# Output projection, residual and LayerNorm of the next tile placed between the feed-forward chunks of this tile

**Profile.** One profiled execution on the slowest core, in us unless ns is written; L12 is line 12 of the kernel. 1 busy time (PEld: TensorE's weight loads), 2 busy tenths in 40 slices (PEclk: granted clock), 3 DMA queues, 4 the chain that ended last, 5 costly groups with the idle time before them and its releaser, 6 DMA issues. The chain is left out here.

```text
span 3415.8 us, 41706 instructions
## 1 busy us (share of the span) xinstructions
PE 3130.5 (92%) x16138; PEld 2036.1 (60%) x16138; DVE 1772.4 (52%) x2373; ACT 1228.9 (36%) x2305; POOL 1943.8 (57%) x896
## 2 busy tenths in 40 slices
PE   7978997999999986978999999999967599999999
PEld 6867885455555545754444444444346488888887
DVE  4526554666666635758777777777449311111110
ACT  2112220455555552222666666666622211111111
POOL 3114333677777776644888888888866443222232
PEclk9979997999999998996999999999988799999999
DMA  5535546444444405535242424242047521111110
GB/s 203 174 123 173 197 148 162 93 100 100 100 100 100 100 17 179 206 140 129 59 91 59 91 58 92 57 93 54 10 140 282 206 74 50 50 50 50 50 47 15
DMA packets 211604, 360.66 MB, mean 106 GB/s; under 512 B 16312, under 2 KB 92600, under 8 KB 207312
## 3 DMA queue, kind: packets, MB, share of 16 engines
q1 hardware_dynamic: 211408, 358.01, 36.5%
HBM read 214.20 MB, written 142.61 MB: 104 GB/s over the span
## 5 line engine op out<-in xcount | busy, mean ns | idle before, releaser
L940 POOL TENSOR_TENSOR e_probs<-e_probs 128x2048 f32<-128x2048 f32 x160 | 733.4, 4585 | 173.1 <-ACT e_probs L1049 168.4
L1049 ACT ACTIVATE e_probs<-e_st 128x512 f32<-128x512 f32 x1024 | 554.2, 598 | 404.0 <-PE e_st L1103 394.1
L975 DVE TENSOR_REDUCE e_neg_max<-e_nat 128x1 f32<-128x1024 f32 x512 | 602.1, 1218 | 146.3 <-PE e_nat L1081 141.3
L940 POOL TENSOR_TENSOR b_probs<-b_probs 128x1536 f32<-128x1536 f32 (+1 forms) x144 | 446.8, 3103 | 224.3 <-ACT b_probs L1049 214.5
L1049 ACT ACTIVATE b_probs<-b_st 128x512 f32<-128x512 f32 (+3 forms) x768 | 350.4, 490 | 386.2 <-PE b_st L1107 298.3
L975 DVE TENSOR_REDUCE b_neg_max<-b_nat 128x1 f32<-128x128 f32 (+7 forms) x512 | 364.7, 751 | 181.2 <-PE b_nat L1085 178.6
L1301 POOL TENSOR_TENSOR m_hid_lo<-m_hid,m_hid_hi 128x512 fp32r<-128x512 f32 x128 | 165.2, 1290 | 463.2 <-DVE m_hid_hi L1322 463.2
L1103 PE MATMUL e_st<-e_qs,e_ks 99*128 99x512 f32 x1024 | 387.1, 428 | 4.3 <-ACT e_probs L1049 2.9
L1081 PE MATMUL e_nat<-e_ks,e_qs 96*128 96x512 f32 x1024 | 343.2, 424 | 39.5 <-DVE e_neg_max L975 27.9
L1322 DVE CAST m_hid_hi<-m_hid 128x512 fp32r<-128x512 f32 x128 | 58.5, 457 | 600.4 <-ACT m_hid L1274 600.4
L1103 PEld LDWEIGHTS e_st<-e_qs,e_ks 99*128 99x128 f32 x1024 | 174.2, 188 | 257.3 <-ACT e_probs L1049 201.1
(11 more groups left out here) (197 smaller groups left out, 5313.2 us busy)
## 6 DMA issues: line engine op xcount, KB each, us to landing
b_qs<-sq_hi SPq DMA_DIRECT2D x30, 512.0 KB, 6.6
b_ks<-sk_hi SPq DMA_DIRECT2D x30, 512.0 KB, 14.1
e_qs<-cq_hi SPq DMA_DIRECT2D x30, 512.0 KB, 6.7
e_ks<-ck_hi SPq DMA_DIRECT2D x30, 512.0 KB, 14.4
d_x<-in_ctx SPq DMA_DIRECT2D x8, 1024.0 KB, 6.1
ck_hi<-d_part_hi SPq DMA_DIRECT2D x32, 256.0 KB, 6.2
ck_lo<-d_part_lo SPq DMA_DIRECT2D x32, 256.0 KB, 6.1
cv<-d_tok_out SPq DMA_DIRECT2D x32, 256.0 KB, 5.1
```

The costliest lines, as they stand in the source:

```text
L940: pool.tensor_tensor(into, into, probs[:, home(n, k), :, first:TOK], ALU.add).then_inc(added, 1)
L975: dve.tensor_reduce(neg_max[:, u:u + 1], nat[:, bank_of[u]:bank_of[u] + banks, 0:keys // banks], AX.XY, ALU.max, negate=True).then_inc(max ...
L1049: act.activation(probs[:, home(n, k), j, first:TOK], st_ps[:, bank_at("scores", blk), first:TOK], ACT.Exp).then_inc(exped, 1)
```

**Timings so far.**

| | us |
|---|---|
| median of three executions | 3414.98 (3411.88 to 3415.19) |
| the profiled execution | 3417.59, span 3415.8 |
| TensorE busy (PE) | 3130.5, 92% |
| VectorE busy (DVE) | 1772.4, 52% |
| GpSimd busy (POOL) | 1943.8, 57% |
| ScalarE busy (ACT) | 1228.9, 36% |
| mean granted TensorE clock | 0.953 of full |

**Task.**

```python
tgt = tgt + _mha_cross(x, memory, ca_in_w, ca_in_b, ca_out_w, ca_out_b)
    # ends with: out @ out_w.T + out_b
x = _layernorm(tgt, n3_g, n3_b)
ff = jax.nn.relu(x @ ff_w1.T + ff_b1) @ ff_w2.T + ff_b2
return tgt + ff
```

**Modification.** The f_ call of `projection_stage` and `mlp_stage` are replaced by one stage, `tail_stage`. It does output projection, residual, LayerNorm and transposition of tile 0, and then the feed-forward of all tiles; between the chunks of tile i it does the same steps for tile i+1 (loaded o split at chunks 0 to 3, projection at chunks 5 to 8, normalising at 11 and 12, transposes around the last two chunks). The sum x and the transposed parts stay in SBUF, so that x2, xt_hi and xt_lo are no longer in DRAM. Raw values lie in the memory of their low parts, which are formed in place. The hidden ring has 2 buffers in place of 4; the PSUM banks for hidden chunks, projections and transposes are one ring of 4. Weights are loaded straight to their place, 8 pieces in flight. The memory of the earlier stages, all but the identity, is freed before the stage. Lines that were removed are left out of this diff where they are those of `mlp_stage` above.

```diff
@@ -1170,193 +1171,381 @@
         sem.clear()
-def mlp_stage(nc, xt_hi, xt_lo, x_src, w1, b1, w2, b2, out):
+def tail_stage(nc, ident, o_src, ow, o_b, x_src, ln_g, ln_b, w1, b1, w2, b2, out):
     NC = FF // P
...
+    LAG, BANKS, HIDS = 2, 4, 2
+    AHEAD = 3
     with ExitStack() as ctx:
...
+        homes = {"": -(-nc.sbuf_base // 64) * 64}
+        def sb(name, shape, dt=F32, over=None):
+            homes[name] = homes[over or ""]
+            if over is None:
+                homes[""] += -(-4 * math.prod(shape[1:]) // 32) * 32
+            return nc.alloc_sbuf_tensor_at("m_" + name, shape, dt, offset=homes[name])
         sem = Semaphores(nc, ctx, "m_")
         w1_hi = sb("w1_hi", [P, NC, KC, P], F32R)
         w1_lo = sb("w1_lo", [P, NC, KC, P], F32R)
         w2_hi = sb("w2_hi", [P, NC, D], F32R)
         w2_lo = sb("w2_lo", [P, NC, D], F32R)
...
+        w1_raw = sb("w1_raw", [P, NC, KC, P], over="w1_lo")
+        w2_raw = sb("w2_raw", [P, NC, D], over="w2_lo")
+        ow_hi = sb("ow_hi", [P, KC, D], F32R)
+        ow_lo = sb("ow_lo", [P, KC, D], F32R)
+        ow_raw = sb("ow_raw", [P, KC, D], over="ow_lo")
+        o_hi = sb("o_hi", [P, KC, TOK], F32R)
+        o_lo = sb("o_lo", [P, KC, TOK], F32R)
+        o = sb("o", [P, KC, TOK], over="o_lo")
+        xn = sb("xn", [P, SUB, D], over="o_hi")
+        x = sb("x", [P, 2, SUB, D])
+        xt_hi = sb("xt_hi", [P, KC, TOK], F32R)
+        xt_lo = sb("xt_lo", [P, KC, TOK], F32R)
+        xt = sb("xt", [P, KC, TOK], over="xt_lo")
+        hid_hi = sb("hid_hi", [P, HIDS, TOK], F32R)
+        hid_lo = sb("hid_lo", [P, HIDS, TOK], F32R)
+        hid = sb("hid", [P, HIDS, TOK], over="hid_lo")
+        o_bias = sb("o_bias", [P, D])
+        b1_sb, b2_sb = sb("b1", [P, NC]), sb("b2", [P, D])
+        gb = sb("gb", [P, 2, KC])
+        stats, mv = sb("stats", [P, SUB, 6]), sb("mv", [P, SUB, 2])
+        var, rstd, power = sb("var", [P, SUB]), sb("rstd", [P, SUB]), sb("power", [P, SUB])
+        ring = ctx.enter_context(nc.psum_tensor("m_ring", [P, BANKS, 512], F32))
         o_ps = ctx.enter_context(nc.psum_tensor("m_o_ps", [P, SUB, 512], F32))
...
+        ow_loaded, ow_hi_done, ow_lo_done = [sem(f"ow_loaded{c}") for c in range(KC)], sem("ow_hi_done"), sem("ow_lo_done")
+        w_loaded = [sem(f"w_loaded{k}") for k in range(8)]
+        w_hi_done, w_lo_done, small_loaded = sem("w_hi_done"), sem("w_lo_done"), sem("small_loaded")
+        o_loaded, o_hi_done, o_lo_done = sem("o_loaded"), sem("o_hi_done"), sem("o_lo_done")
+        x_loaded, biased, mixed, joined = [sem(f"x_loaded{k}") for k in range(2)], sem("biased"), sem("mixed"), sem("joined")
+        power_set, measured, aggregated, var_ready, rstd_ready = (sem("power_set"), sem("measured"), sem("aggregated"),
+                                                                 sem("var_ready"), sem("rstd_ready"))
+        normed, turned, turned_out, xt_hi_done, xt_lo_done = (sem("normed"), sem("turned"), sem("turned_out"),
+                                                              sem("xt_hi_done"), sem("xt_lo_done"))
+        rebiased, h_filled, relu_done = sem("rebiased"), sem("h_filled"), sem("relu_done")
+        hid_hi_done, hid_lo_done, multiplied = sem("hid_hi_done"), sem("hid_lo_done"), sem("multiplied")
+        summed, stored = sem("summed"), sem("stored")
         pieces = []
         for c in range(NC):
...
+            pieces.append((w1.rearrange("(k p) f -> p k f", p=P)[:, :, c * P:(c + 1) * P], w1_hi[:, c], w1_lo[:, c], w1_raw[:, c]))
+            pieces.append((w2[c * P:(c + 1) * P, :], w2_hi[:, c, :], w2_lo[:, c, :], w2_raw[:, c, :]))
+        SPLIT_AT, BIAS_AT, MIX_AT, JOIN_AT, NORM_AT, REBIAS_AT = 0, 4, 5, 6, 11, 13
+        turns = [("mix", u) for u in range(SUB)] + [("turn", k) for k in range(KC)]
+        for i in range(TILES):
+            for c in range(NC):
+                turns.append(("hidden", i * NC + c))
+                if i < TILES - 1 and 0 <= c - MIX_AT < SUB:
+                    turns.append(("mix", (i + 1) * SUB + c - MIX_AT))
+            if i < TILES - 1:
+                turns += [("turn", (i + 1) * KC + k) for k in range(KC)]
+        turn_of = {what: r for r, what in enumerate(turns)}
+        bank_at = lambda what, number: ring[:, turn_of[what, number] % BANKS, :]
+        assert homes[""] <= nc.sbuf_usable_end
         with nc.Block() as block:
             @block.sync
             def _(sp):
...
+                def load_o(i):
+                    if i >= 1:
+                        sp.wait_ge(mixed, i * SUB)
+                    sp.dma_start(o[:], o_src[i // HALVES, i % HALVES]).then_inc(o_loaded, 16)
+                def load_x(i):
+                    if i >= 2:
+                        sp.wait_ge(stored, (i - 1) * 16)
+                    sp.dma_start(x[:, i % 2], x_src[i // HALVES, i % HALVES]).then_inc(x_loaded[i % 2], 16)
+                def store(i):
+                    sp.wait_ge(summed, (i + 1) * SUB)
+                    sp.dma_start(out[i // HALVES, i % HALVES], x[:, i % 2]).then_inc(stored, 16)
+                load_o(0)
+                for c in range(KC):
+                    sp.dma_start(ow_raw[:, c, :], ow[c * P:(c + 1) * P, :]).then_inc(ow_loaded[c], 16)
+                load_x(0)
+                for dst, src in ((o_bias[:], o_b.partition_broadcast(P)), (gb[:, 0, :], ln_g), (gb[:, 1, :], ln_b),
+                                 (b1_sb[:], b1), (b2_sb[:], b2.partition_broadcast(P))):
+                    sp.dma_start(dst, src).then_inc(small_loaded, 16)
+                for u in range(len(pieces)):
+                    if u >= len(w_loaded):
+                        sp.wait_ge(w_loaded[u % 8], 16 * (u // 8))
+                    sp.dma_start(pieces[u][3], pieces[u][0]).then_inc(w_loaded[u % 8], 16)
+                    if u == 2 * AHEAD:
+                        load_o(1)
+                        load_x(1)
+                for i in range(TILES):
+                    if i + 2 < TILES:
+                        load_o(i + 2)
+                    store(i)
+                    if i + 2 < TILES:
+                        load_x(i + 2)
                 sp.wait_ge(stored, 16 * TILES)
             @block.scalar
             def _(act):
...
+                def split_o(i, c):
+                    if c == 0:
+                        act.wait_ge(o_loaded, (i + 1) * 16)
+                        if i >= 1:
+                            act.wait_ge(turned, i * KC)
+                    act.copy(o_hi[:, c, :], o[:, c, :]).then_inc(o_hi_done, 1)
+                def split_w(u):
+                    act.wait_ge(w_loaded[u % 8], 16 * (u // 8 + 1))
+                    act.copy(pieces[u][1], pieces[u][3]).then_inc(w_hi_done, 1)
+                def turn_out(i, k):
+                    act.wait_ge(turned, i * KC + k + 1)
+                    if i >= 1 and k == 0:
+                        act.wait_ge(h_filled, i * NC)
+                    act.activation(xt[:, k, :], bank_at("turn", i * KC + k), ACT.Identity,
+                                   bias=gb[:, 1, k:k + 1], scale=gb[:, 0, k:k + 1]).then_inc(turned_out, 1)
+                def relu(i, c):
+                    n = i * NC + c
+                    act.wait_ge(h_filled, n + 1)
+                    if n >= HIDS:
+                        act.wait_ge(multiplied, n - HIDS + 1)
+                    act.activation(hid[:, c % HIDS, :], bank_at("hidden", n), ACT.Relu,
+                                   bias=b1_sb[:, c:c + 1]).then_inc(relu_done, 1)
+                for c in range(KC):
+                    split_o(0, c)
+                    act.wait_ge(ow_loaded[c], 16)
+                    act.copy(ow_hi[:, c, :], ow_raw[:, c, :]).then_inc(ow_hi_done, 1)
                 for u in range(2 * AHEAD):
...
+                    split_w(u)
+                act.wait_ge(small_loaded, 16 * 5)
+                for k in range(KC):
+                    turn_out(0, k)
+                for i in range(TILES):
                     for c in range(NC):
...
+                        if i == 0 and c + AHEAD < NC:
+                            split_w(2 * (c + AHEAD))
+                            split_w(2 * (c + AHEAD) + 1)
+                        if i < TILES - 1 and c == NC - 1:
+                            turn_out(i + 1, 0)
+                            turn_out(i + 1, 1)
+                        relu(i, c)
+                        if i < TILES - 1 and 0 <= c - SPLIT_AT < KC:
+                            split_o(i + 1, c - SPLIT_AT)
+                        if i < TILES - 1 and c == NC - 1:
+                            turn_out(i + 1, 2)
+                            turn_out(i + 1, 3)
             @block.gpsimd
             def _(pool):
...
+                pool.memset(power[:], -0.5).then_inc(power_set, 1)
+                pool.wait_ge(power_set, 1)
+                def split_o(i, c):
+                    pool.wait_ge(o_hi_done, i * KC + c + 1)
+                    pool.tensor_tensor(o_lo[:, c, :], o[:, c, :], o_hi[:, c, :].bitcast(F32),
```

(193 more changed lines are left out.)

47 lines of the change are left out of this document (removed).

**Outcome.** Faster: a run takes 1.6% less time than it did.

The changed kernel takes 3359.1 us (3358.2 to 3360.62, four executions) against 3415.09 us of the kernel before (3411.88 to 3415.41, four executions): ratio 0.9839, 95% interval 0.9822 to 0.9856, 56 us less. The profiled execution has a span of 3358.2 us against 3415.8. HBM traffic fell from 356.8 MB (read and written) to 306.5 MB.

What follows compares the result with a forecast made beforehand. TensorE bounds only the feed-forward, not the projection. 2551 + 713 + 78 + 19 + 8 + 2 + 8 (last sum and store) = 3379 us span against 3415.8; gain taken as 41 rather than 37: 3374 us, range 3356 to 3394.

Steps and rivals of the forecast that it cites:

- What the projection stage waited for: Projection stage, 2512.00 to 2683.50: TensorE busy 117.24 us at mean granted clock 0.83, DMA engines carrying 248 GB/s.
- The stage boundary: Between projection and feed-forward: TensorE's 20.6 us wait for the transposed input read back from DRAM disappears.
- The price of a matmul: Last stage: 0.232 us each, 3072 feed-forward matmuls 713 us and 336 mixing matmuls 78 us, some waits already included.
- Tile 0: Start of last stage: normalising until 2544.58, sixteen transposes, VectorE's four casts and low parts; first feed-forward matmul near 2551 us.
- Tile boundaries: Seven in the feed-forward: two VectorE splits ahead of the last hidden chunk's, 1.2 us each, 8 us.
- Transposes: Tiles 1 to 7 in the merged stage: 112 on TensorE at 0.17 us, 19 us.
- Low clock after tile 0's wait: Start of the feed-forward: clock recovery after the wait costs 2 us.
- The strongest way to the other side: Feed-forward, two hidden buffers: GpSimd's queue delays TensorE 0.7 us in 128 chunks, 90 us lost, 3464 us; slower, chance 0.02.
- the stores and loads: Between projection and feed-forward: stores of x2, xt_hi and xt_lo and their loads disappear; no separate size given.

**Why the prediction was right, and which of its terms were off.**

The forecast was 3374 us, 41 us gained, range 3356 to 3394. Measured were 3359.1 us, 56 us gained: inside the range and in the forecast direction, but the gain was larger by a third. The mechanism forecast (feed-forward matmuls fill the waits of the projection, and the stage boundary goes) is the main one; a second, the addresses of the hidden buffers, was not foreseen.

**The main cause.** TensorE waits less. Count 0.2267 us a matmul and 0.13 us a transpose as work; then TensorE's lost time in the last two stages fell from 88 to 29 us. Of the 88, 15 us were a slow spacing of matmuls (below). 46 us were lost to waits and low clock in the projection stage, where VectorE was busy 125.76 of 149.50 us and TensorE had only 104 us of work, and 20 us between the last transpose and the first feed-forward matmul. These two are filled with feed-forward matmuls now or gone; 29 us is all that is lost afterwards. This is worth 46 to 50 us: 46 between the two orders of work when both have their hidden buffers at the fast addresses (3404.81 and 3358.34 us, the latter with DRAM traffic added), and 50 when both have them at the slow ones (3417.58 and 3367.27 us). The other 9 to 13 us (12 and 13 between the same matmuls of the traces) come from these addresses: the new stage lays the hidden buffers out at the same place modulo 128 bytes as the weights, which has nothing to do with its order of work.

Two more kernels bear on it. With the same stage kept in SBUF but the next tile's projection done in one block between the tiles, the kernel took 3453.69 us, 95 us more than interleaved and slower than the kernel before. With the 50 MB of DRAM traffic put back beside the interleaved work it took 3358.34 us, as without. So within the new stage it is the interleaving that pays, as it spreads VectorE's work over a stretch that TensorE fills, and keeping data in SBUF is not enough by itself. How the 46 to 50 us divide between the projection's waits and the stage boundary was not measured by a kernel of its own; the trace of the kernel before gives 46 and 20 us as lost there.

**What the projection stage waited for.** The forecast set a busy time of 117.24 us beside 248 GB/s of DMA traffic and named no wait inside the stage. There 17.8 of TensorE's 31.5 us of waits ended with VectorE, 7.8 with GpSimd and 5.9 with ScalarE. Part of the 7.8 us may be the traffic's, as ScalarE's cast ahead of GpSimd waited for its load.

**The stage boundary.** The forecast read its 20.6 us as a wait for input read back from DRAM. That is the load of tile 0, which had been stored over 100 us before; it was issued at 2682.84 us, after the store of the last tile's low parts, sent at 2674.22 us, had landed and the stage had ended. So a large part of it is the boundary and not the trip. An earlier load in the old order of work was not tried, and might win some of it back without the merged stage.

**The price of a matmul: the term that failed.** The terms of the forecast added up to 3379 us of span, 21 more than the 3358.2 measured, and some 5 us were then taken off for waits held in the price. That price was 0.232 us for all 3408 matmuls behind the start, from 703 us for 3036 of them in the kernel before. But hardly a wait was in it: it was a slower spacing, as twelve output matmuls took 2.80 us with no wait between them. In the changed kernel they take 2.72 us, 0.2267 us each, and 3408 x 0.0053 = 18 us is what the sum had too much. Moving the hidden buffers alone in the kernel before, to the same place modulo 128 as the weights, gave 3404.81 against 3417.58 us; shifting them by 64 bytes in the changed kernel cost 12 us between first and last output matmul. Nothing in the order of work announced this; it stood in the lines that lay out SBUF. The measured time still lies inside the range because this was 38 us wide; nothing in the forecast's reasons had room for this effect.

**Tile 0.** The forecast let the first feed-forward matmul start at 2551 us; it started at 2554.67. VectorE's cast was priced at 0.42 us. It took 1.50 us while GpSimd was adding a bias to the sum x and 1.48 us while GpSimd was forming weight low parts, but 0.42 us when GpSimd was idle; the low parts on VectorE took 1.63 and 0.69 us. The Trainium skill, SBUF — State Buffer, section "SBUF: two separate sides", says that VectorE and GpSimd share a pair of ports held by one of them for a whole instruction, and that the other blocks, where VectorE runs in a two-port mode or has two inputs in SBUF. The trace agrees with 1.50 against 0.42 us and 1.63 against 0.69 us.

**Tile boundaries, transposes, clock.** The seven tile boundaries were priced at 8 us, because two of the next tile's splits on VectorE stand ahead of the last hidden chunk's. TensorE waited 5.3 us in seven waits, each for the low part of the last hidden chunk, which is the mechanism named. Transposes were priced at 0.17 us and take 0.13, 112 of them 14 us and not 19. Low clock after tile 0's wait was priced at 2 us without a row for it; the first 13 matmuls took 5.6 us at a granted clock of 0.50, 2.7 us too many. With these terms the sum of 3379 becomes 3379 + 3.7 - 18 - 2.7 - 4.7 + 0.7 = 3358 us of span, against 3358.2. The terms were taken from the trace that they are compared with, so this shows only that none is missing.

**The strongest way to the other side.** The two hidden buffers in place of four, and GpSimd's longer queue, were to cost up to 0.7 us a chunk. They cost nothing outside the boundaries: TensorE has seven waits for a low part in 128 chunks.

**DRAM.** The forecast counted the stores and loads among what disappears. Beside a TensorE that is kept full, bytes cost nothing: with the traffic back at 356.8 MB the kernel took 3358.34 us. The Trainium skill, SBUF — State Buffer, section "SBUF: two separate sides", says that DMA and engine accesses to SBUF cannot conflict; this run agrees for the 17 MB of its added traffic that is read from SBUF, while the other 34 MB go from DRAM to DRAM.

**What to carry to other kernels.**

Where a stage limited by VectorE stands beside one limited by TensorE, compare the busy times in each stretch: merged, TensorE's sum is left and little more, 828 us here from first to last matmul for what took 887 (13 us of these 59 are the buffers' addresses). Keeping data in SBUF without merging the order may lose, as the 3453.69 us show. Before merging two stages, look at what the wait between them is for: here it was a load whose data had lain ready for over 100 us. When matmuls of one shape have two spacings in a trace with no wait between them, look at where their operands lie before you call the excess a wait, and take a spacing from starts of whole groups rather than from a count in a window.

**What the runs showed of the hardware.**

The spacing of fp32r matmuls of 128x128 by 512 depends on where the hidden buffers, their stationary operand, lie in SBUF relative to the moving one. Both at 64 modulo 128 bytes (the kernel before with its hidden buffers moved) or both at 0 (the changed kernel): 0.2267 us. Stationary at 0 and moving at 64 (the kernel before), or the other way round (the shifted kernel): 0.2333 us, and the group of twelve that follows is slowed too, 2.75 in place of 2.72 us, although its own operands lie alike. Over the feed-forward that is 13 us of 703. Only the hidden buffers were moved, and all other operands lie with the weights, so that it is this pair of operands that matters is the likely reading and not shown apart. Whether 128 bytes is the period, and what in the memory does it, was not tried.
